# Attention's batch loop written out, and its PSUM banks dealt out in one unbroken rotation of three

## The diff under test

The two rotations of PSUM banks are now computed from a running count over all steps and quads, modulo three, instead of from the position inside a pair of steps (scores) or inside a quad (row scores). The waits follow: each bank is awaited at the tile three back. The loop over the batches is a Python loop, so all four batches are written out as instructions on SyncE, GpSimd, ScalarE, TensorE and VectorE. No operation on data is added or removed.

```diff
--- before.py
+++ after.py
@@ -40,8 +40,7 @@
 K_PART = (0, 0, 1, 1, 2, 0)
 Q_PART = (0, 1, 0, 1, 0, 2)
 STACK_DMAS = 2 * PARTS
-SCORE_BANKS = (0, 1, 2, 0, 1, 2, 0, 1)
-SCORES_BACK = (2, 2, 5, 3, 3, 3, 3, 3)
+SCORE_BANKS = 3
 ROW_BANK, ROW_BANKS = 3, 3
 KS_STEPS = 2 * TB
 MAX_UNITS = QH * TB * 2
@@ -474,9 +473,8 @@
                     if not (last and j == NQ - 1):
                         load_maxima((j + 1) % NQ, q + (j + 2))
 
-            with sp.Fori(0, NB - 1) as b:
-                batch(b, False)
-            batch(NB - 1, True)
+            for b in range(NB):
+                batch(b, b == NB - 1)
 
 
             sp.wait_ge(stack_ready[NQ - 1], 16 * STACK_DMAS * NB)
@@ -671,9 +669,8 @@
                                 pool.wait_ge(pv_done, (q + j) * KS_STEPS + 2)
                                 values(0, 0)
 
-            with pool.Fori(0, NB - 1) as b:
-                batch(b, False)
-            batch(NB - 1, True)
+            for b in range(NB):
+                batch(b, b == NB - 1)
 
 
             pool.wait_ge(w_out_proj, 32)
@@ -843,7 +840,7 @@
                         act.wait_ge(pv_done, step + 1)
                         for m in range(QH):
                             act.wait_ge(score_ready, step * QH + m + 1)
-                            act.activation(PB[:, ks % 2, m, :], ps[:, SCORE_BANKS[ks % 2 * QH + m], :], ACT.Exp,
+                            act.activation(PB[:, ks % 2, m, :], ps[:, (step * QH + m) % SCORE_BANKS, :], ACT.Exp,
                                            scale=float(HD) ** -0.5).then_inc(exp_done, 1)
                         for n, job, arg in uses_at(j, last, ks):
                             if job == "ln":
@@ -857,9 +854,8 @@
                             context_out(b, j - 1, 1)
                 context_out(b, NQ - 1, 1)
 
-            with act.Fori(0, NB - 1) as b:
-                batch(b, False)
-            batch(NB - 1, True)
+            for b in range(NB):
+                batch(b, b == NB - 1)
 
 
             def context_transposed_out(t):
@@ -1107,10 +1103,10 @@
             def row_scores(j, q, n):
 
                 m, qt, kh = n // (2 * TB), n // 2 % TB, n % 2
-                if not (isinstance(q, int) and q * MAX_UNITS + n < ROW_BANKS):
-
-                    pe.wait_ge(max_taken, q * MAX_UNITS + max(n - ROW_BANKS + 1, 0))
-                pe.matmul(ps[:, ROW_BANK + n % ROW_BANKS, :], QS[0:ROWS, j, m, qt * P:(qt + 1) * P],
+                unit = q * MAX_UNITS + n
+                if unit >= ROW_BANKS:
+                    pe.wait_ge(max_taken, unit - ROW_BANKS + 1)
+                pe.matmul(ps[:, ROW_BANK + unit % ROW_BANKS, :], QS[0:ROWS, j, m, qt * P:(qt + 1) * P],
                           KS[0:ROWS, j, m, kh * HALF:(kh + 1) * HALF], start=True, stop=True).then_inc(max_scored, 1)
 
             def transpose_maxima(n, use):
@@ -1121,9 +1117,9 @@
             def scores(j, step, ks, m):
 
                 half, kt = ks // TB, ks % TB
-                n = ks % 2 * QH + m
-                pe.wait_ge(exp_done, step * QH + (m + 5 - SCORES_BACK[n]))
-                pe.matmul(ps[:, SCORE_BANKS[n], :], KS[0:SROWS, j, m, kt * P:(kt + 1) * P],
+                n = step * QH + m
+                pe.wait_ge(exp_done, n + 5 - SCORE_BANKS)
+                pe.matmul(ps[:, n % SCORE_BANKS, :], KS[0:SROWS, j, m, kt * P:(kt + 1) * P],
                           QS[0:SROWS, j, m, half * HALF:(half + 1) * HALF], start=True, stop=True).then_inc(score_ready, 1)
 
             def weigh_values(q, j, ks, m):
@@ -1206,9 +1202,8 @@
                     if job == "ctx":
                         transpose_context(q - 1 if ks == 1 else q, arg, base + n)
 
-            with pe.Fori(0, NB - 1) as b:
-                batch(b, False)
-            batch(NB - 1, True)
+            for b in range(NB):
+                batch(b, b == NB - 1)
 
 
             def ctx_transposes(t):
@@ -1609,7 +1604,7 @@
 
             def row_max(q, n):
                 dve.wait_ge(max_scored, q * MAX_UNITS + n + 1)
-                dve.tensor_reduce(MX[:, n:n + 1], ps[:, ROW_BANK + n % ROW_BANKS, :], AX.X, ALU.max).then_inc(max_taken, 1)
+                dve.tensor_reduce(MX[:, n:n + 1], ps[:, ROW_BANK + (q * MAX_UNITS + n) % ROW_BANKS, :], AX.X, ALU.max).then_inc(max_taken, 1)
 
             def minus_maxima(q):
                 dve.wait_ge(max_taken, (q + 1) * MAX_UNITS)
@@ -1685,9 +1680,8 @@
                                 else:
                                     normalize_context(b, j, arg)
 
-            with dve.Fori(0, NB - 1) as b:
-                batch(b, False)
-            batch(NB - 1, True)
+            for b in range(NB):
+                batch(b, b == NB - 1)
 
 
             dve.wait_ge(tri_ready, 1)
```

## The computation

```python
x = x + attention(layernorm(x), key, value, Wqkv, Wproj, bproj)      # the part that the change touches
x = x + ffn(layernorm(x), ...)     # 8 experts, top 1, and a shared one
x = x + mamba(layernorm(x), ...)
x = x + ffn(layernorm(x), ...)

# attention, x is (4, 1024, 256), 16 heads of 16
mixed = x @ Wqkv.T                                  # q, k, v
attn = einsum('gqd,gkd->gqk', q, k) * 16 ** -0.5    # 64 groups of 1024 x 1024
attn = softmax(attn, axis=-1)
ctx = einsum('gqk,gkd->gqd', attn, v)
out = ctx @ Wproj.T + bproj
```

## Where the time went without the edit

| | |
|---|---|
| time, median of 3 runs | 1907.67 us (1904.8 to 1907.84) |
| the profiled execution: its span | 1904.5 us |
| TensorE busy, whole span | 1772.4 us (93%) |
| VectorE busy, whole span | 1249.9 us (66%) |
| ScalarE busy, whole span | 946.0 us (50%) |
| second pass of the loop, 323.2 to 552.2 us: length | 229.0 us |
| the same stretch: TensorE, VectorE, ScalarE busy | 218.0, 183.2, 147.4 us |
| L1612, row maxima, 1024 of them | 681 ns each |
| L846, exponentials, 1024 of them | 600 ns each |
| clock granted to TensorE in attention's stretches | 0.98 to 1.00 of full speed |

### Profiler output for the unedited kernel

One profiled execution on the slowest core, in us unless ns is written; L12 is line 12 of the kernel. 1 busy time (PEld: TensorE's weight loads), 2 busy tenths in 40 slices (PEclk: granted clock), 3 DMA queues, 4 the chain that ended last, 5 costly groups with the idle time before them and its releaser, 6 DMA issues.

```text
span 1904.5 us, 29631 instructions
## 1 busy us (share of the span) xinstructions
PE 1772.4 (93%) x8030; PEld 817.6 (43%) x8031; DVE 1249.9 (66%) x2448; ACT 946.0 (50%) x1848; POOL 516.3 (27%) x602
## 2 busy tenths in 40 slices
PE   4999998999989999999989899988899999989998
PEld 2123333233323334222246566543646464645665
DVE  2988887888778887788435622386867676763224
ACT  1066665676656665666754233236363636323331
POOL 3411110111101111110301556320707061634651
PEclk9599999999999999999999999999999999999999
DMA  5232213223212322112212222420000000043225
GB/s 104 38 52 35 42 19 55 35 34 57 27 32 35 57 34 35 16 19 35 89 61 89 100 74 86 130 67 28 1 6 23 6 22 22 0 155 99 89 83 193
DMA packets 63222, 104.13 MB, mean 55 GB/s; under 512 B 10737, under 2 KB 39538, under 8 KB 62834
## 3 DMA queue, kind: packets, MB, share of 16 engines
q1 hardware_dynamic: 53682, 80.24, 19.7%
q0 software_dynamic: 7680, 20.98, 3.6%
q10 hardware_dynamic: 1728, 1.27, 0.2%
HBM read 44.39 MB, written 23.07 MB: 35 GB/s over the span
## 4 chain that ended last, share of the span: by engine, by line
PE 76%; DVE 6%; ACT 5%; POOL 5%; issue 5%; DMA 1%; SPq 0%; POOLq 0%; DVEq 0%; ACTq 0%
PE ps L1138 14%; PE ps L1113 12%; PE ps L1126 12%; PE ps L1363 7%; PE ps L1379 3%; ACT PB L846 3%; PE ps L1093 3%; PE ps L1452 3%; PE ps L1316 3%; DVE MX L1612 3%; PE ps L1442 3%; PE ps L1270 3%; PE ps L1275 2%; POOL G L753 2%; PE ps L1226 1%
## 5 line engine op out<-in xcount | busy, mean ns | idle before, releaser
L846 ACT ACTIVATE PB<-ps 128x512 f32<-128x512 f32 x1024 | 551.4, 600 | 305.6 <-PE ps L1126 305.1
L1612 DVE TENSOR_REDUCE MX<-ps 128x1 f32<-128x512 f32 x1024 | 643.7, 681 | 78.6 <-PE ps L1113 73.9
L1113 PE MATMUL ps<-KS,QS 96*128 96x512 bf16 x1024 | 411.2, 404 | 15.0 <-DVE MX L1612 8.0
L1126 PE MATMUL ps<-QS,KS 99*128 99x512 bf16 x1024 | 364.0, 386 | 24.8 <-ACT PB L846 22.6
L1138 PE MATMUL ps<-PB,VQ 128*32 128x512 f32 x2048 | 280.4, 604 | 0.2
L1113 PEld LDWEIGHTS ps<-KS,QS 96*128 96x128 bf16 x1024 | 100.6, 98 | 325.6 <-DVE MX L1612 257.2
L1126 PEld LDWEIGHTS ps<-QS,KS 99*128 99x128 bf16 x1024 | 99.4, 99 | 173.6 <-ACT PB L846 114.9
L1363 PE MATMUL ps<-ARENA,XRT 128*128 x320 | 150.8, 593 | 0.7 <-ACT XRT L927 0.7
L1875 DVE TENSOR_TENSOR H<-ps,SGR 128x256 f32<-128x256 f32 x80 | 33.9, 424 | 178.1 <-ACT SGR L933 178.1
L623 POOL TENSOR_TENSOR HML<-R,zeros 128x512 bf16<-128x512 f32 x32 | 40.8, 1274 | 372.2 <-DVE R L1601 372.2
L631 POOL TENSOR_TENSOR VQ<-VS,zeros 128x512 f32<-128x512 f32 x16 | 20.3, 1271 | 330.0 <-PE ps L1138 275.4
(11 more groups left out here) (242 smaller groups left out, 2502.1 us busy)
## 6 DMA issues: line engine op xcount, KB each, us to landing
QS<-HML SPq DMA_DIRECT2D x96, 128.0 KB, 6.0
KS<-HML SPq DMA_DIRECT2D x96, 128.0 KB, 6.4
ARENA<-in_w_gu SPq DMA_DIRECT2D x16, 512.0 KB, 6.8
experts_x<-XS SPq DMA_DIRECT2D x16, 512.0 KB, 2.9
XS<-experts_y SPq DMA_DIRECT2D x16, 512.0 KB, 4.9
XIN<-in_x SPq DMA_DIRECT2D x16, 256.0 KB, 4.4
XB<-XNT SPq DMA_DIRECT2D x4, 1024.0 KB, 5.3
X<-in_x SPq DMA_DIRECT2D x4, 1024.0 KB, 9.1
```

What stands on the lines that cost most here:

```text
L846: act.activation(PB[:, ks % 2, m, :], ps[:, SCORE_BANKS[ks % 2 * QH + m], :], ACT.Exp, scale=float(HD) ** -0.5).then_inc(exp_done, 1)
L1113: pe.matmul(ps[:, ROW_BANK + n % ROW_BANKS, :], QS[0:ROWS, j, m, qt * P:(qt + 1) * P], KS[0:ROWS, j, m, kh * HALF:(kh + 1) * HALF], start= ...
L1126: pe.matmul(ps[:, SCORE_BANKS[n], :], KS[0:SROWS, j, m, kt * P:(kt + 1) * P], QS[0:SROWS, j, m, half * HALF:(half + 1) * HALF], start=True ...
L1612: dve.tensor_reduce(MX[:, n:n + 1], ps[:, ROW_BANK + n % ROW_BANKS, :], AX.X, ALU.max).then_inc(max_taken, 1)
```

## A guess before measuring

TensorE was taken to bound attention; gains of 40 us (score banks), 9 (row-score banks) and 12 (loop edges) make 61, less 15 coming back through VectorE, net 46: 1862 us, 8 times in 10 within 1845 to 1882.

## Measured

Faster: a run takes 2.8% less time than it did.

The kernel takes 1853.23 us (median of 4 runs, 1849.15 to 1854.8) against 1906.39 us before (4 runs). The ratio is 0.9719, with a 95% interval of 0.9705 to 0.9733: 53.2 us less. The prediction was 1862 us, within 1845 to 1882.

The account below looks back on a forecast made before the run.

Parts of the forecast that it names:

- Score banks: Attention's even steps: first two scores wait on banks taken two tiles back; three back throughout saves 92 x 0.43 = 40 us.
- What comes back: Attention's shortened steps: VectorE falls behind and TensorE waits for its banks, costing 4 us a batch, 15 in all.
- Row-score banks: First row score of a quad waits for all maxima before it; removing about 11 waits of 0.8 us saves 9 us.
- Loop edges: Two batch-loop edges, each a 3.30 us gap plus 2.7 us at the lower clock level; removing them saves 12 us.
- The rival: Written-out batches: instruction fetching causes some 20 more stalls of 3.3 us, ending at 1915 us; chance of slower 0.04.

## Review

### Why the prediction came out right, and which terms were off

**The main cause.** TensorE was the bound engine of attention, and it lost time at two kinds of place: when a PSUM bank was asked for too early, and at the hardware loop's edge. Putting the score banks in one unbroken rotation of three is the main part, 30.8 us of the 53.2: with the batch loop written out and nothing else changed the kernel took 1893.3 us, with the score rotation added 1862.5. Writing the loop out gives 12.8 us by itself (1906.2 to 1893.3), and the row-score rotation added to the written-out loop without the other 11.4 us (1893.3 to 1881.9). In one batch TensorE was busy for 218.0 of 229.0 us and is now for 210.7 of 211.5.

**Score banks: the mechanism was right, the size too large.** The prediction read that the first two scores of an even step waited for banks used two tiles back, that such a step took 3.27 us against 2.84, and that a rotation three back would lose no time: 92 waits of 0.43 us, 40 us. All steps of that kind now take 2.84 to about 2.9 us, except one or two in each quad that take 2.95 to 3.06. Two things take the term down to 30.8 us. The first is the fourth batch. It had 32 waits for exponentials, and 16 of them have stayed. They belong to its last 20 steps, where no row scores are left to compute: a step there has too little work for TensorE, and ScalarE's four exponentials of 0.60 us set the pace. Every other one of these steps took 2.61 us with the old rotation, so a wait there cost 0.2 us and not 0.43. In the chain after the change a step is 2.39 us:

```profile
888.01 0.99 PE ps L1134 x8
...
889.36 0.61 ACT PB L843
...
890.01 0.39 PE ps L1122
890.40 0.99 PE ps L1134 x8
```

So the fourth batch gained 8.5 us by the score rotation, where 32 x 0.43 = 13.8 had been put down. The second is that a shortened step does not always come down to 2.84 us. The count itself was near: 22 steps of the second and of the third batch each take 3.27 us with the loop written out, 9.5 us a batch, of which the score rotation recovers 7.6. Most of the rest is what VectorE takes back (next paragraph), which the prediction had as a term of its own; another 0.4 to 0.5 us are four steps that take 2.96 us, with half of the row maxima left out too, and what holds them up is open.

**What comes back: too large.** The prediction let VectorE fall behind in the shorter steps and take back 4 us a batch, 15 in all. This is the term that failed most. A batch has 64 steps and 181.3 us of VectorE's work in 211.5 us. With half of every row maximum left out the kernel took 1828.3 us, but nearly all of that was won ahead of the batches, where the chain runs over VectorE's maxima alone and the first weighing of values came 21.0 us earlier. Inside attention a batch was shorter by only 1.5 us and the fourth by 0.8, some 5 us in all, of which about 1 at the batches' edges was there before the change. In the steps it is seen as 0.05 us in seven of a batch's steps (2.89 against 2.84 us), 0.15 in each of four just behind a change of quad in the row scores and 0.2 in one more. That the three row banks catch the rest of VectorE's short bursts of other work fits this, but no run varied their number.

**Row-score banks: right.** Put at 9 us, from three waits a batch of 0.8 us; with the loop written out, the row rotation alone gave 11.4 us, 10.3 of them in attention's batches. There are four such waits in each of the first three batches, one of them worth half. The first row score of a quad asked for a bank that had been used only one tile back, because the count began anew at 64 tiles, which three does not divide.

**Loop edges: right; the loop's own steps were left out.** Put at 12 us for the two edges: 3.3 us of gap and 2.7 us at the lower clock level. The loop written out alone gave 12.8 us. In attention's batches it gave 14.9: 11.0 at the two edges (5.55 and 5.4; of each 3.3 us is the gap and some 2.2 the lower clock level) and 3.9 in small delays of the loop's steps, which the prediction had put at nothing. The part of the kernel behind attention took 2.1 us longer in that profile. In the gap the granted clock fell to the lower level, 1.2 GHz of 2.4, after TensorE had stood still from 323.2 to 326.4 us. In the kernel before, by stretches (length, busy time of each engine with its instructions, granted clock, DMA share, GB/s), it stood at 0.52 from 326.4 to 332 us and at full level behind:

```profile
323.20:326.40 3.20, 0.00 (x0) 0.00 (x0) 0.68 (x2) 0.00 (x0) 0.00 (x0) 0.77 0.05 12
326.40:332.00 5.60, 5.51 (x14) 2.02 (x14) 3.53 (x6) 3.31 (x6) 0.00 (x0) 0.52 0.02 4
332.00:340.00 8.00, 7.75 (x38) 2.46 (x36) 4.86 (x8) 4.52 (x10) 0.00 (x0) 1.00 0.00 0
```

That the gap is the wait for the instructions at the branch's target was not tried by itself. In the first gap the two instruction queues moved three packets, which fits it and does not prove it. The Trainium skill, "Runtime: NRT & Kernel Launch", section on instruction fetch mechanics, says that instructions are prefetched in sequence and that a taken branch out of the fetched window stalls until its target has arrived. The trace agrees with that rule: two gaps of 3.3 us at the two branches back, none where the loop falls through to the fourth batch, and none at any batch edge of the written-out kernel.

**The rival, that four times the code would stall the engines: not so.** The kernel written out shows no gap at all at a batch's edge, and its profile shows fewer instructions run (25602 against 29631), presumably since the loop's counting of wait values is gone, and fewer bytes fetched as instructions (56 packets and 0.92 MB on the main instruction queue, against 68 and 1.11). The 1915 us given for this case do not come out of its own terms either: 20 stalls of 3.3 us on top of the 61 us of gain make 1913.

**The sum.** 61 us had been read off as gain and 15 taken off. Measured in attention alone, from its first weighing of values to its last, the whole change gives 56.9 us net, and with the 4 us that VectorE takes back 61 before that. The agreement of the two sums of 61 is partly luck: the score term was about 5 us too large (40 against 31.3 and VectorE's 4), and the steps of the loop (4 us, put at nothing) and the row-score term (9 against 10.3) made up for it. The prediction erred on the safe side by 9 us, through what VectorE takes back: 15 put down, about 4 found.

One more piece is open. In the profiled executions the part behind attention, which the change does not touch, took 934.8 us after and 930.2 before, with a mean granted clock of 0.98 against 0.99 there. The other four kernels lie between 930.2 and 933.3. It may go with the clock, but no run isolates it. With the start of the kernel, 0.9 us longer than before, it is why the profiled span fell by 51.5 us while attention, from its first weighing to its last, gained 56.9.

### What to carry to other kernels

A rotation of banks must not begin anew at a step, a pair of steps or a tile group whose count its length does not divide: list for each use how many uses back its bank was taken, and look for the wait at the smallest distance: here two back cost 0.43 us a time and one back 0.82, with three banks each. The Trainium skill, "Perfetto Trace Analysis", section "Optimization Strategy", says that the same gap repeating on the engine that should be saturated can mean too little PSUM for the next tile; the trace agrees on the sign, a wait in many of the even steps, but here the order of the same three banks was cure enough, without a fourth. Before a gain is cut down for a second engine that "will fall behind", take its busy time over the new length of the stretch: here, at 181 of 211.5 us, with three buffers between, it took back at most 1.5 us a batch.

### What the runs showed of the hardware that had not been expected

A waiting step costs more than its wait. The wait for an exponential is recorded as about 0.25 us (4.5 us in 18), and the step is 0.43 us longer, since the first matmul behind it advances at 0.39 us instead of 0.22. A wait for a row maximum is recorded as 0.6 us and costs 0.82. Where TensorE has slack, as in the fourth batch's last steps, a wait cost only 0.2.

A hardware loop's edge cost 5.4 to 5.55 us on TensorE, 3.3 us of it idle and the rest at the lower clock level (granted 0.52), and steps inside the loop were slower too, by 1.3 us a pass of 229.
